# First attention of a fused kernel: values read in place, pairs unrolled, queries projected by rounded products of split operands

**Trace summary.** One profiled execution on the slowest core, in us unless ns is written; L12 is line 12 of the kernel. 1 busy time (PEld: TensorE's weight loads), 2 busy tenths in 40 slices (PEclk: granted clock), 3 DMA queues, 4 the chain that ended last, 5 costly groups with the idle time before them and its releaser, 6 DMA issues. The chain is left out here.

```text
span 3442.8 us, 45823 instructions
## 1 busy us (share of the span) xinstructions
PE 3218.1 (93%) x14076; PEld 1836.8 (53%) x14076; DVE 2321.5 (67%) x3670; ACT 1646.1 (48%) x1848; POOL 1303.0 (38%) x610
## 2 busy tenths in 40 slices
PE   6999999999999999999999979799999999999578
PEld 4556556556555565565565446445545545544358
DVE  4674675675665756746746534787787777777679
ACT  3443443443443434434434412466566565565378
POOL 1764774664755646747646722200000000000103
PEclk9999999999999999999999989799999999999788
DMA  6564553554545555544545332323223223222202
GB/s 184 120 139 113 133 142 95 124 132 120 127 104 137 124 130 124 129 113 119 131 109 136 75 116 61 81 47 66 60 47 68 60 45 69 60 44 53 79 8 90
DMA packets 250579, 336.97 MB, mean 98 GB/s; under 512 B 35912, under 2 KB 170896, under 8 KB 250448
## 3 DMA queue, kind: packets, MB, share of 16 engines
q1 hardware_dynamic: 250448, 335.45, 40.1%
HBM read 81.57 MB, written 27.26 MB: 32 GB/s over the span
## 5 line engine op out<-in xcount | busy, mean ns | idle before, releaser
L863 POOL TENSOR_TENSOR a_prob_sum<-a_prob_sum,a_prob 128x1024 f32<-128x1024 f32 x384 | 923.7, 2406 | 114.3 <-ACT a_prob L588 88.6
L588 ACT ACTIVATE a_prob<-a_t 128x1024 f32<-128x1024 f32 x512 | 518.0, 1025 | 742.4 <-PE a_t L433 734.7
L1659 DVE TENSOR_REDUCE a_mhalves<-a_m 128x1 f32<-128x512 f32 x1024 | 682.2, 688 | 186.0 <-PE a_m L1393 182.5
L731 DVE TENSOR_REDUCE a_mhalves<-a_m 128x1 f32<-128x512 f32 x1024 | 688.7, 690 | 170.7 <-PE a_m L397 157.9
L1562 ACT ACTIVATE a_prob<-a_t 128x1024 f32<-128x1024 f32 x512 | 513.2, 1026 | 240.1 <-PE a_t L1413 232.2
L440 PE MATMUL a_o<-a_prob,a_v_pair 128*64 128x512 f32 x2048 | 497.1, 607 | 0.0
L1393 PE MATMUL a_m<-a_vh,a_qz 128*128 128x512 f32 x1024 | 446.7, 464 | 33.2 <-DVE a_mhalves L1659 14.9
L397 PE MATMUL a_m<-a_kh_n,a_qz 128*128 128x512 f32 x1024 | 407.5, 428 | 20.5 <-DVE a_mhalves L731 8.6
L863 POOL TENSOR_TENSOR a_prob_sum<-a_prob 128x1024 f32<-128x1024 f32 x64 | 151.5, 2367 | 593.2 <-ACT a_prob L588 593.2
L1393 PEld LDWEIGHTS a_m<-a_vh,a_qz 128*128 128x128 f32 x1024 | 183.9, 190 | 356.9 <-DVE a_mhalves L1659 300.7
L425 PE MATMUL a_t<-a_q_hl,a_k_hh 128*128 128x512 f32 x1024 | 334.3, 408 | 10.5 <-DMA a_k_hh<-a_kh_n 10.1
(11 more groups left out here) (253 smaller groups left out, 3878.8 us busy)
## 6 DMA issues: line engine op xcount, KB each, us to landing
a_k_hh<-a_kh_n SPq DMA_DIRECT2D x256, 256.0 KB, 4.5
a_k_lm<-a_kl_n SPq DMA_DIRECT2D x128, 256.0 KB, 4.9
a_v_pair<-a_v_all SPq DMA_DIRECT2D x64, 512.0 KB, 5.3
a_wk<-wk_parts SPq DMA_DIRECT2D x64, 256.0 KB, 2.8
a_q_hl<-a_qz SPq DMA_DIRECT2D x128, 128.0 KB, 2.4
a_q_hm<-a_qz SPq DMA_DIRECT2D x128, 128.0 KB, 2.4
a_q_hl<-a_ql_n SPq DMA_DIRECT2D x128, 128.0 KB, 2.4
a_vs<-a_vh SPq DMA_DIRECT2D x256, 64.0 KB, 2.3
```

The source lines that it names most:

```text
L588: nc.scalar.activation(prob[:, t % RING], ps_t[t % 2][:, :, :], ACT.Exp, scale=SCALE0).then_inc(s_exp, 1)
L731: nc.vector.tensor_reduce(mhalves[:, qt, hd, n:n + 1], ps_m[:, n, :], AX.X, ALU.max).then_inc(s_max, 1)
L863: nc.gpsimd.tensor_tensor(acc, prob[:, (t - 1) % RING] if t == 1 else acc, prob[:, t % RING], ALU.add).then_inc(s_acc, 1)
L1659: nc.vector.tensor_reduce(mhalfs[:, u, qt, h, k:k + 1], ps_m[:, k, :], AX.X, ALU.max).then_inc(s_max, 1)
```

**Timings so far.**

| | before |
|---|---|
| median of 3 runs | 3449.44 us |
| profiled execution, its own time | 3444.66 us |
| its span in the profile | 3442.8 us |
| PE (TensorE matmul) busy | 3218.1 us, 93% |
| DVE (VectorE) busy | 2321.5 us, 67% |
| ACT (ScalarE) busy | 1646.1 us, 48% |
| POOL (GpSimd) busy | 1303.0 us, 38% |
| hardware DMA queue, share of 16 engines' span | 40.1% |

**Task.**

```python
def _L0_xattn_ref(query, context, w_q, w_kv, w_out, b_out):
    ...
    q = query @ w_q
    kv = context @ w_kv
    k, v = jnp.split(kv, 2, axis=-1)
    ...
    scores = jnp.einsum('bhqd,bhkd->bhqk', q, k) * SCALE
    attn = jax.nn.softmax(scores, axis=-1)
    out = jnp.einsum('bhqk,bhkd->bhqd', attn, v)
    out = out.transpose(0, 2, 1, 3).reshape(B, NQ, INNER)
    return out @ w_out + b_out
...
x = x + _L0_xattn_ref(_layernorm(x, axis=-1), ctx_768, L0_xattn_w_q, L0_xattn_w_kv, L0_xattn_w_out, L0_xattn_b_out)
...
```

**Modification.** Queries: the weights are split at the start into a high and a low part, stored to DRAM as `wq_parts` and loaded from there for each pair; the turned rows `xnT` are split into `xnT` and `xnT_low`. Each half of the contraction then takes three rounded products (high by high, low by high, high by low) where it took one f32 product. Values: TensorE reads them from `v_all`; `v_pair`, its DMAs and the waits on them are gone. On TensorE the loop over three times two pairs becomes six pairs written out; the other engines keep their loops. In the pair that turns the query rows of the next batch, the last two value products move ahead of the query projection.

```diff
...
         wv = sb("wv", [P, 4, H0 * HD0], F32R)
-        wq = sb("wq", [P, 2, DCH, P])
+        wq = sb("wq", [P, 2, 2 * DCH, P], F32R)
...
         rstd = sb("rstd", [P, QT])
         xn = sb("xn", [P, QT, D])
-        xnT = sb("xnT", [P, DCH, NQ])
+        xnT = sb("xnT", [P, DCH, NQ], F32R)
+        xnT_low = sb("xnT_low", [P, DCH, NQ], F32R)
         v_all = sb("v_all", [P, KT, H0 * HD0])
-        v_pair = sb("v_pair", [P, 2, KT, P])
...
         raw_v = oT[:, 0:4, :].rearrange("p (c a) n -> p c (a n)", c=2)
         raw_k = oT[:, 4:8, :].rearrange("p (c a) n -> p c (a n)", c=2)
+        raw_q = prob[:, 0:2, :, :].rearrange("p c a n -> p c (a n)")
+        high_q = prob[:, 2:4, :, :].rearrange("p c a n -> p c (a n)").bitcast(F32R)
+        low_q = raw_q.bitcast(F32R)
...
@@ -237,16 +244,12 @@
             def load_w(pr, col):
                 u = pr.set
-                sp.dma_start(wq[:, u], d["wq"][bass.ds(col, 1)].rearrange("a (c k) n -> k (a c) n", k=P)
+                sp.dma_start(wq[:, u, :, :].bitcast(F32),
+                             wq_parts[bass.ds(col, 1), :, :, :].rearrange("a p c n -> p (a c) n")
                              ).then_inc(s_w[u], 16)
                 sp.dma_start(wk[:, u, :, :].bitcast(F32),
                              wk_parts[bass.ds(col, 1), :, :, :].rearrange("a p c n -> p (a c) n")
                              ).then_inc(s_w[u], 16)
-
-            def load_values(nx):
-
-                sp.wait_ge(s_pv, KT * nx.g)
-                sp.dma_start(v_pair[:, nx.set], v_all[:, :, bass.ds(nx.p * P, P)]).then_inc(s_vp[nx.set], 16)
...
-                sp.wait_ge(s_va, KT // 2 * (b + 1))
-                sp.wait_ge(s_vd, KT // 2 * (b + 1))
-                sp.dma_start(v_pair[:, 0], v_all[:, :, 0:P]).then_inc(s_vp[0], 16)
-                load_values(pair(b, 1))
...
@@ -313,15 +312,12 @@
                 with sp.Fori(0, NP // 2 - 2) as h:
                     for v in range(2):
                         stack(pair_in_loop(b, h, v + 1), pair_in_loop(b, h, v + 2))
-                        load_values(pair_in_loop(b, h, v + 1))
                 stack(pair(b, NP - 2), pair(b, NP - 1))
-                load_values(pair(b, NP - 2))
                 if not last:
                     sp.wait_ge(s_ln, 14 * (b + 2))
                     load_context(b + 1)
                 stack(pair(b, NP - 1), None if last else pair(b + 1, 0))
-                load_values(pair(b, NP - 1))
                 if not last:
                     stack(pair(b + 1, 0), pair(b + 1, 1))
...
+            for c in range(DCH):
+                sp.dma_start(raw_q[:, c, :].rearrange("p (a n) -> p a n", a=NP),
+                             d["wq"][:, c * P:(c + 1) * P, :].rearrange("a k n -> k a n")).then_inc(s_qw, 16)
...
+
+            sp.wait_ge(s_qh, DCH)
+            sp.wait_ge(s_qlo, DCH)
+            for n, part in enumerate((high_q, low_q)):
+                for c in range(DCH):
+                    sp.dma_start(wq_parts[:, :, n * DCH + c, :].rearrange("a p n -> p a n"),
+                                 part[:, c, :].bitcast(F32).rearrange("p (a n) -> p a n", a=NP)
+                                 ).then_inc(s_qs, 16)
             sp.wait_ge(s_ws, 64)
+            sp.wait_ge(s_qs, 2 * DCH * 16)
             load_w(pair(0, 0), 0)
             load_w(pair(0, 1), 1)
...
-                pe.matmul(ps_x[:], wq[:, u, 0, :], xnT[:, 0, :], start=True, stop=False)
-                pe.matmul(ps_x[:], wq[:, u, 1, :], xnT[:, 1, :], start=False, stop=True).then_inc(s_kq, 1)
+                for c in range(DCH):
+                    pe.matmul(ps_x[:], wq[:, u, c, :], xnT[:, c, :], start=(c == 0), stop=False)
+                    pe.matmul(ps_x[:], wq[:, u, DCH + c, :], xnT[:, c, :], start=False, stop=False)
+                    mm = pe.matmul(ps_x[:], wq[:, u, c, :], xnT_low[:, c, :], start=False, stop=(c == DCH - 1))
+                mm.then_inc(s_kq, 1)
...
                 pe.wait_ge(s_exp, KT * pr.g + t + 1)
                 for hd in range(2):
                     mm = pe.matmul(ps_o[hd * HD0:(hd + 1) * HD0, :],
-                                   v_pair[:, pr.set, t, hd * HD0:(hd + 1) * HD0], prob[:, t % RING, hd, :],
+                                   v_all[:, t, (2 * pr.p + hd) * HD0:(2 * pr.p + hd + 1) * HD0],
+                                   prob[:, t % RING, hd, :],
                                    start=(t == 0), stop=(t == KT - 1))
                 mm.then_inc(s_pv, 1)
...
                 maxima(2)
                 scores(pr, 2, among())
                 maxima(1)
-                pe.wait_ge(s_vp[pr.set], 16 * pr.loads)
-
                 pe.wait_ge(s_oraw, pr.g)
                 probs_v(pr, 0)
                 probs_v(pr, 1)
...
                 probs_v(pr, 4)
                 probs_v(pr, 5)
+                if turned is not None:
+                    probs_v(pr, KT - 2)
+                    probs_v(pr, KT - 1)
                 if nn is not None:
                     if turned is not None:
                         pe.wait_ge(s_xnT, turned + 1)
+                        pe.wait_ge(s_xl, turned + 1)
                     project_q(nn)
                     if turned is not None:
                         pe.wait_ge(s_cl, 2 * (turned + 1))
                     project_k(nn)
-                probs_v(pr, KT - 2)
-                probs_v(pr, KT - 1)
+                if turned is None:
+                    probs_v(pr, KT - 2)
+                    probs_v(pr, KT - 1)
                 denominators(pr, nx, nn)
...
             def batch(b, last):
-                with pe.Fori(0, NP // 2 - 1) as h:
-                    for u in range(2):
-                        attend(pair_in_six(b, h, u), pair_in_six(b, h, u + 1), pair_in_six(b, h, u + 2))
+                for p in range(NP - 2):
+                    attend(pair(b, p), pair(b, p + 1), pair(b, p + 2))
                 if last:
                     attend(pair(b, NP - 2), pair(b, NP - 1), None)
                     attend(pair(b, NP - 1), None, None)
...
-
-                    act.wait_ge(s_vp[0], 16 * (NP // 2) * (b + 1))
-                    act.wait_ge(s_vp[1], 16 * (NP // 2) * (b + 1))
                     for t in range(0, KT, 2):
                         keep_v(b + 1, t)
...
             keep_turned(0)
+            act.wait_ge(s_qw, 16 * DCH)
+            for c in range(DCH):
+                nc.scalar.copy(high_q[:, c, :], raw_q[:, c, :]).then_inc(s_qh, 1)
             keep_v(0, 0)
             keep_v(0, 2)
             act.wait_ge(s_ws, 64)
+            act.wait_ge(s_qs, 2 * DCH * 16)
...
+
+            def split_turned_low(b):
+
+                dve.wait_ge(s_xnT, b + 1)
+                nc.vector.tensor_tensor(xnT_low[:], ps_m[:], xnT[:], ALU.subtract).then_inc(s_xl, 1)
...
                 if split is not None:
                     split_context_low(split, 0)
                     split_context_low(split, 1)
+                    split_turned_low(split)
...
-
-                    dve.wait_ge(s_vp[0], 16 * (NP // 2) * (b + 1))
-                    dve.wait_ge(s_vp[1], 16 * (NP // 2) * (b + 1))
                     keep_v(b + 1, 1)
...
+            split_turned_low(0)
+            for c in range(DCH):
+                dve.wait_ge(s_qh, c + 1)
+                nc.vector.tensor_tensor(low_q[:, c, :], raw_q[:, c, :], high_q[:, c, :], ALU.subtract
+                                        ).then_inc(s_qlo, 1)
...
+        wq_parts = nc.dram_tensor("wq_parts", (NP, P, 2 * DCH, P), F32, kind="Internal").ap()
         wk_parts = nc.dram_tensor("wk_parts", (NP, P, 4, P), F32, kind="Internal").ap()
...
```

More of the change, by code:

```diff
@@ L102, in normalise_rows, with first_attention @@
     scale_rows(nc, dve, xb, mv, rstd, xn, s_rstd, count, s_ln)
-def first_attention(nc, ident, ident_r, ones, mhalf, d, wk_parts, ctx_parts, x_next):
+def first_attention(nc, ident, ident_r, ones, mhalf, d, wq_parts, wk_parts, ctx_parts, x_next):
     with ExitStack() as ctx:
@@ L178, in first_attention @@
         s_w = [sem("w_loaded0"), sem("w_loaded1")]
-        s_vp = [sem("v_pair0"), sem("v_pair1")]
         s_ln = sem("ln_steps")
@@ L183, in first_attention @@
         s_tr = sem("transposed")
-        s_xnT = sem("xnT_ready")
+        s_xnT = sem("xnT_high")
+        s_xl = sem("xnT_low")
+        s_qw = sem("raw_query_weights")
+        s_qh = sem("query_weights_high")
+        s_qlo = sem("query_weights_low")
+        s_qs = sem("wq_parts_stored")
         s_vps = sem("v_projected")
@@ L564, in _ @@
                     pe.wait_ge(s_xnT, 1)
+                    pe.wait_ge(s_xl, 1)
                     project_q(first)
@@ L2287, in build @@
         ctx_parts = nc.dram_tensor("ctx_parts", (B, P, 3, NK), F32, kind="Internal").ap()
-        first_attention(nc, ident, ident_r, ones, mhalf, d, wk_parts, ctx_parts, x_first)
+        first_attention(nc, ident, ident_r, ones, mhalf, d, wq_parts, wk_parts, ctx_parts, x_first)
         spare = sb("spare", [P, FFT, D])
```

**Effect.** The edit cost 0.67% of the run time.

The changed kernel takes 3469.96 us (median of 4 runs, 3466.85 to 3471.23) against 3446.42 us for the kernel before on the same chip: ratio 1.0067, 95% interval 1.005 to 1.0085. It is 23.5 us slower, where 3430 us was forecast.

The account below looks back on a forecast made before the run. The prediction took TensorE to set the pace in the first attention (busy 683.43 of 700 us). From 3449.4 us it took 25 for queries and 2 for edges, added 8 for the start: 3430 us, range 3417 to 3445.

Parts of the forecast that it names:

- Query projection: First attention, TensorE: six rounded products replace two f32 products per pair of heads, saving 0.34 to 0.44 us, 25 us as middle.
- The upper figure: Query projection's larger saving, 0.44 us a pair: six rounded products at 0.23 us take 1.38 us, against 1.82 us before.
- The start: Before the first query product: four more stores of split weights, after one more copy and subtraction, cost about 8 us.
- The pair that turns the query rows: Values moved ahead of the projection cover the added subtraction, but nothing covers the split before the denominators; taken as even.
- Values read in place and pairs unrolled leave the same products on TensorE: First attention: same TensorE products; freed queue and dropped value copies may end short waits at batch edges, saving 2 us.
- The strongest way to a slower kernel: Query saving only lengthens other waits in each pair; start costs 8 us, seven batch turns 1.5 us each: 3468 us; slower 0.08.

**Why the prediction was wrong.**

The forecast was 3430 us, and 3469.96 us was measured. The main cause of the measured loss is the unrolling of TensorE's inner loop inside an outer loop that stayed. Done alone to the kernel before it made the kernel 36.6 us slower (3482.3 against 3445.71 us); with the outer loop written out too, so that nothing jumps back, the changed kernel took 3428.0 in place of 3469.96 us; with the inner loop put back (every pair reading the value columns of one of the first two pairs), it took 3433.56 us.

- **Query projection, forecast to save 0.34 to 0.44 us in each of 64 pairs, 22 to 28 us.** The mechanism is right, and the size came out just under the forecast: six rounded products take 1.50 us where two f32 products took 1.82 us, the steady pair went from 25.97 to 25.65 us, 20.5 us in all. The upper figure had all six at 0.23 us, but the first still takes 0.34 us.
- **The start, forecast to cost 8 us.** Right: the first query product came at 41.70 in place of 33.18 us, 8.5 us later, behind four more stores of weight parts.
- **The pair that turns the query rows, taken as even.** Right to within the size of this sum: the wait ahead of its query projection grew from 0.92 to 1.22 us. With the unrolling undone, the whole kernel came out at the sum of the other terms (3433.56 us; 3446 - 20.5 + 8.5 is 3434).
- **"Values read in place and pairs unrolled leave the same products on TensorE", with 2 us of gain for edges. This is the step that failed.** The products are the same, but the code is not. In the profile of before, TensorE ran 968 matmuls and 968 weight loads in a batch, about 104 and 102 of them for a pair. With its loop of three times two pairs, four of the eight pairs ran from the code of two others, so the body of the outer loop held about 1936 - 4 x 206 = 1112 of these instructions; written out, it holds 984 + 984 = 1968. Waits and register instructions come on top. The shorter body fetched no code at all inside the loop over batches (0 packets of 16,384 bytes in 1480 us); the longer fetched 66, two of them close together at each jump back, where TensorE stood for 4.8 to 5.2 us.
- **What a stall costs is more than its length.** In it the granted clock fell from 1.00 to 0.50, 2.4 to 1.2 GHz, and stood there while the first products of the next batch ran: 1.8 us more for the same products. A batch took 6.87 us longer than with the outer loop written out too (247.45 against 240.58 us), six batches 41.2 us.
- **The balance.** 20.5 us saved, 8.5 us paid at the start, 12 us gained. The six stalls cost 41 us against straight code, but with both loops kept the same edges had cost 1.0 us each, so about 35 us of that is new: 35 - 12 is 23 us, and 23.5 us was measured. Putting the inner loop back took off 36.4 us (3469.96 to 3433.56 us). The 2 us forecast for edges did not show: the waits there summed to 10.1 us over seven edges in the kernel before and again with the inner loop put back.
- **The strongest way to a slower kernel was the wrong one.** It was told as a chain of waits that would swallow the 0.32 us of each pair, giving 3468 us. That figure lies 2 us from the result, but no pair swallowed anything.
- **What the profile of before could have told.** That the loops cost time was already visible there, as waits of 1.5 us at six batch edges and 1.15 us at the seventh, put down to a key transfer. With the copied values gone and nothing else done to that transfer, the loop that was put back still had 1.5 and 1.17 us; with the outer loop written out it was 0.5 us at all seven. The page's line of the instruction queue (54 packets for the whole program, 127 with the change) was not read either, and it is the line that tells a resident loop from a streamed one.

The Trainium skill, "Runtime: NRT & Kernel Launch", section "Instruction fetch mechanics", says that code is fetched ahead in blocks of 16 KiB (256 instructions), in sequence, and that a taken branch to code outside the window held, of two blocks, stops the engine until a block has come. The traces agree with the sequence and with the stop: 16,384-byte packets that cost nothing in straight code, and 4.8 to 5.2 us at each jump of the long body. They do not agree with a window of two blocks, and here the measurement decides: the body of 1112 matmuls and weight loads, more than four such blocks by an estimate from that page, jumped back six times with 0 packets fetched. The same section gives TensorE room for 2048 instructions. By an estimate from that page the limit lies between the two bodies only if the long one, with 1968 matmuls and weight loads, passes 2048 by its waits and register instructions; these were not counted, and no run here placed the limit closer.

The Trainium skill, "TensorE: Matmul & The Clock Gate", section "HAM oscillation — how this bites in real kernels", describes waits that send the array back to the slow clock so that the next work starts cold. The trace agrees: 0.50 granted behind each 5 us stall, and 1.00 right behind waits of 0.5 to 1.5 us. One of the short ones has a slow stretch near it all the same: in the kernel before, waits of 1.51 and 1.36 us stood within 5 us of each other (ending at 1534.15 and 1538.71), and the granted clock was 0.57 from 1539.5 to 1543.5 us.

**What to carry to other kernels.**

Before writing out a loop, look at what encloses it: if an outer loop stays, count the instructions of the whole outer body and look at the page's instruction queue before and after; either keep the body short enough that this queue is silent inside the loop, or write out everything, so that nothing jumps back. The half way cost 36.6 us by itself here; the whole way was 5.6 us better than both loops kept (3428.0 against 3433.56 us). And a wait that stands at a loop's edge and is put down to a transfer deserves doubt: it may be the loop.

**What the runs showed of the hardware.**

- A loop over code that is on the chip costs about 1.0 us at the edge of a batch (1.50 against 0.52 us of waiting with the outer loop written out), where TensorE had just waited for other engines. About 0.3 us of it can be the jump, as the last edge, which has none, waits 1.17 us. The jumps of the inner loop, with products still under way, cost nothing that could be seen (the 0.96 us between batches of 241.54 and 240.58 us is the edge's). That the drained queue at the edge is what exposes this cost fits these numbers, but was only argued.
- At a jump back to code that has to be fetched TensorE stood for 4.8 to 5.2 us, and for 5.7 to 6.6 us in the kernel with unrolling alone, where the DMA engines were 0.96 busy in the one stall measured; 0.94 and 0.95 us of waiting stood at the last edge of these two kernels, without a jump.
- Streaming code in sequence cost nothing that could be seen: 48 packets in 1480 us with everything written out, steady pairs of 25.67 us (25.65 us in the changed kernel) and 0.52 us at every edge.
